# Graph attention in two layers: TensorE's order of a layer-0 step, with the values moved from its head to behind turn unit 1

## The edit

The order in which TensorE works through a step of layer 0 is changed; the operations, and the orders of the other engines, stay.

```diff
-    PE_ORDER = "V0 V1 V2 V3 S12 T0 T1 T2 S13 T3 T4 F T5 P S20 T6 T7 S21"
+    PE_ORDER = "T0 S12 T1 V0 V1 V2 V3 T2 S13 T3 T4 F T5 P S20 T6 T7 S21"

     ACT_ORDER = "C0 C1 O0 C2 C3 C4 C5 E0 C6 C7 E1"

     DVE_ORDER = "M0 M1 C1 M2 M3 F0 P0 C5 C6 C7"
```

## The program it belongs to

```python
def layer0(x1, x2, v, adj):              # 8 heads
    q = x1 by heads * 32 ** -0.5; k = x2 by heads; vv = v by heads
    scores = where(adj > 0, q @ k.T, -9e15)
    return softmax(scores) @ vv
def layer1(h, W, adj):
    Wh = h @ W.T
    sim = Wh @ Wh.T / (norms * norms.T + 1e-8)
    return softmax(where(adj > 0 or diagonal, sim, -inf)) @ Wh
x = layernorm(x + layer0(x, x2, v, adj))
x = layernorm(x + layer1(x, W, adj))
```

## The kernel as it stood

| | before |
|---|---|
| median of 3 runs | 808.41 us (805.15 to 809.56) |
| profiled execution: its own time | 807.29 us |
| profiled execution: span | 805.5 us |
| granted TensorE clock, mean | 0.982 |
| TensorE matmul busy | 748.8 us (93%) |
| TensorE weight loads busy | 589.8 us (73%) |
| VectorE busy | 613.0 us (76%) |
| ScalarE busy | 606.3 us (75%) |
| GpSimd busy | 179.6 us (22%) |

### One profiled run, no edit

How to read it: one execution, slowest core, us unless ns; L and a number is a source line. 1 busy time by engine, 2 the same in 40 slices (tenths; PEclk the granted TensorE clock), 3 DMA queues, 4 the chain that set the end, 5 groups by cost and what they waited for, 6 DMA issues and landing times. The chain is left out here.

```text
span 805.5 us, 16721 instructions
## 1 busy us (share of the span) xinstructions
PE 748.8 (93%) x6404; PEld 589.8 (73%) x6404; DVE 613.0 (76%) x1049; ACT 606.3 (75%) x926; POOL 179.6 (22%) x185
## 2 busy tenths in 40 slices
PE   4469899999999999999999999998869999999995
PEld 3357677777778777877787777776558888888885
DVE  5978899889889989898899898986554464454644
ACT  4438698899899989989889889996595655475551
POOL 3779910201100200110110000134821211121120
PEclk9889999999999999999999999999999999999998
DMA  9894305610420230240220220000000000000000
GB/s 275 251 253 161 119 2 131 132 27 9 90 38 15 64 70 14 55 80 14 55 53 14 54 54 1 2 2 2 0 1 1 2 27 1 1 27 1 27 1 27
DMA packets 61757, 43.27 MB, mean 54 GB/s; under 512 B 51696, under 2 KB 56048, under 8 KB 59632
## 3 DMA queue, kind: packets, MB, share of 16 engines
q1 hardware_dynamic: 59616, 41.95, 20.8%
q10 hardware_dynamic: 2064, 0.26, 0.3%
HBM read 25.43 MB, written 2.10 MB: 34 GB/s over the span
## 5 line engine op out<-in xcount | busy, mean ns | idle before, releaser
L590 PE MATMUL turn_ps<-ident,prob 128*128 128x128 f32 x2048 | 261.8, 274 | 0.1
L812 ACT ACTIVATE prob<-prob,neg_max 128x2048 f32<-128x2048 f32 x128 | 257.6, 2021 | 1.5 <-DVE neg_max L1004 1.5
L590 PEld LDWEIGHTS turn_ps<-ident,prob 128*128 128x128 f32 x2048 | 238.0, 142 | 26.7 <-issue 0.8
L820 ACT COPY pt<-turn_ps 128x512 f32<-128x512 f32 x360 | 194.1, 603 | 80.1 <-PE turn_ps L590 78.7
L570 PE MATMUL score_ps<-k_hl,q_hl 128*128 128x512 f32 x512 | 186.0, 445 | 22.4 <-DVE neg_max L1004 13.8
L1004 DVE CUSTOM_DVE_ANT_0 prob<-score_ps,mask,neg_max 128x1024 f32<-128x1024 f32 x128 | 164.4, 1284 | 34.0 <-PE score_ps L570 19.6
L1004 DVE CUSTOM_DVE_ANT_0 prob<-score_ps,mask 128x1024 f32<-128x1024 f32 x128 | 155.8, 1217 | 3.2 <-POOL mask L440 2.2
L638 PE MATMUL o_ps<-pt,raw_v 128*32 128x256 f32 x2048 | 127.7, 389 | 4.7 <-DVE pt L1031 4.7
L570 PEld LDWEIGHTS score_ps<-k_hl,q_hl 128*128 128x128 f32 x512 | 77.8, 192 | 55.8 <-DVE neg_max L1004 40.4
L1031 DVE COPY pt<-turn_ps 128x512 f32<-128x512 f32 x152 | 98.6, 685 | 15.5 <-PE turn_ps L590 13.1
L638 PEld LDWEIGHTS o_ps<-pt,raw_v 128*32 128x32 f32 x2048 | 60.5, 111 | 63.2 <-issue 32.2
(11 more groups left out here) (109 smaller groups left out, 566.1 us busy)
## 6 DMA issues: line engine op xcount, KB each, us to landing
adj_in<-in_adj SPq DMA_DIRECT2D x12, 1024.0 KB, 5.8
q_hl<-stage SPq DMA_DIRECT2D x56, 128.0 KB, 2.4
k_hl<-stage SPq DMA_DIRECT2D x56, 128.0 KB, 2.4
attn<-in_adj SPq DMA_DIRECT2D x4, 1024.0 KB, 7.4
raw_q<-in_x SPq DMA_DIRECT2D x8, 256.0 KB, 4.6
raw_v<-in_v SPq DMA_DIRECT2D x8, 256.0 KB, 3.4
x_raw<-in_x SPq DMA_DIRECT2D x1, 2048.0 KB, 8.4
raw_k<-in_x SPq DMA_DIRECT2D x7, 256.0 KB, 5.4
```

Source lines behind the costliest of these rows:

```text
L590: mm = pe.transpose(turn_ps[bank_of(s, u)][:, j * P:(j + 1) * P], prob[:, (s % 2) * QT + i, (g * TG + j) * P:(g * TG + j + 1) * P], ident[:])
L812: nc.scalar.activation(prob[:, slot, :], prob[:, slot, :], ACT.Exp, bias=neg_max[:, r, 1:2], scale=-1.0, accum_out=row_sum[:, r:r + 1]).th ...
L820: nc.scalar.copy(pt[:, g * TG:(g + 1) * TG, i * P:(i + 1) * P], turn_ps[bank_of(s, u)][:].rearrange("p (a b) -> p a b", a=TG)).then_inc(ac ...
```

## Measured

Slower: a run takes 10.3% more time than it did.

| | before | after |
|---|---|---|
| median | 808.39 us (4 runs) | 891.48 us (4 runs, 887.89 to 893.38) |
| ratio, 95% interval | | 1.103 (1.098 to 1.108) |
| profiled execution: its own time, span | 807.29 us, 805.5 us | 887.89 us, 886.1 us |
| 60 us to the end of layer 0 (mostly steps) | 60 to 560 us | 60 to 640 us |
| granted TensorE clock in that stretch | 0.99 | 0.99 |

A forecast was written before the change was run, and what follows sets the result against it. The prediction took TensorE to bound layer 0, with V filling a gap that VectorE's chain makes; 60 steps x 1.41 us = 85 us on 808 us gave 893 us, 8 in 10 between 862 and 914.

The forecast's parts named there:

- The step grows by V's 1.86 us less the 0.45 us of the next turn unit T0, which now stands in the gap: 1.41 us.: Layer 0, TensorE: V leaves a filled gap for the loop, T0 leaves the loop; each step grows by 1.41 us.
- S12 starts as long after T7 as before.: Layer 0, seam between steps: the chain T7, C7, M0, S12 keeps its length, about 2.45 us, while TensorE idles.
- It happens in some 60 steps: 85 us.: Layer 0: the 60 steps where S12 waits for M0 already each grow by 1.41 us, 85 us in all.
- The first steps: Start of layer 0: steps limited by loads and masks may hide a little of the loss; no size given.
- The chain T7, C7, M0 is what S12 waits for.: Layer 0 seam: VectorE copies T7 only after its end, then runs M0, which empties S12's score slot; about 2.45 us.
- T0, which waits for the exponential E0, still fits before S12.: Layer 0 seam: T0, some 0.45 us, waits for the exponential ending at 312.04 and still fits before 313.2.
- Idle gaps could lower the granted clock.: TensorE in layer 0: idle gaps could lower its granted clock, which would add time; no size given.
- VectorE catches up in the longer steps, and the time stays: Layer 0: M0 has ended when TensorE reaches S12; time stays about 806 us; chance within half a per cent 0.02.

## Looking back

### Why the prediction was right, and which of its terms missed

The forecast was 893 us; the kernel took 891.48 us, against 808.39 us. The cause is a filled gap that was emptied. Behind the last turn units T6 and T7 of a step (four transposes each), VectorE copies them out of PSUM (C6, C7) and only then runs the first mask pass M0 of the next step, which frees the score slot that TensorE's score unit S12 writes. From S21, the score unit behind T7, to S12 that takes 2.33 us, and before the change TensorE spent most of it on the values V, 1.86 us. The change puts V behind S12, so about 1 us of that time passes in idling, and V is then paid for in full.

- *The step grows by V's 1.86 us less the 0.45 us of the next turn unit T0, which now stands in the gap: 1.41 us.* Measured from S12 to S12: 7.94 to 9.34 us in a step that also turns an output (F), 7.40 to 8.82 us without, so 1.40 and 1.42 us. With the values moved and T0 left behind S12, so that nothing filled the gap, the step without F grew by 1.86 us and the kernel took 922 us; with two of the four values units left in the gap it took 840 us; with all four and T0 there, 807 us. The time follows what fills the gap.
- *S12 starts as long after T7 as before.* This missed by a little. From S21 to S12 the time fell from 2.50 to 2.33 us: before the change V, and not M0, ended last (S12 started 0.23 us after M0's end, now 0.07 us). From S12 to S13 it grew by 1.57 us, from 1.80 to 3.37, and not by 1.41: a turn unit in a row of three takes 0.41 us from start to start, T1 alone ahead of V takes 0.53. The two misses, -0.17 and +0.16 us, cancel. T0's 0.45 us was called a third of 1.47 us, which is 0.49; with T0 alone moved ahead of S12, S12 to S13 became 0.46 us shorter.
- *It happens in some 60 steps: 85 us.* 83.1 us were measured, as much as 59 times 1.41 us. The count came out partly by luck. It was read from waits of S12's weight load for M0, 29.0 us in 60 cases, but TensorE's matmuls for scores waited for M0 only 4.2 us, in 4 cases. And the steps do not add alike: at S12 of step 8 the changed kernel was only 1.2 us behind (114.25 against 113.08 us). The first steps, some of which take far longer in both kernels (step 2 takes 12.7 us in each), hide nearly all, as the prediction allowed. The next 54 steps added 75.7 us, 1.40 us each, and what follows some 4 us.
- *The chain T7, C7, M0 is what S12 waits for.* Right in the main: where VectorE ran M0 ahead of C6 and C7, the kernel with the values moved alone went from 922 to 836 us and the changed one from 891 to 843 us, 1.29 and 0.65 us of it in each of the 54 steps. The same order of VectorE in the kernel before took 818 us, 10 us more, and 0.34 us more a step. All three kernels with that order also came to step 8 sooner, by 8 us or more, for a reason that stays open, so not all of the gain is the chain's. T7 itself is not what VectorE waits for: in the trace of the kernel before C7 runs straight behind C6 and starts 0.2 us after T7's end. VectorE waits for T6 in some steps (12.7 us in 15 cases after the change), and in others its copies follow its earlier work almost without a break. That work begins with the mask pass M3, which in a step without F now waits 1.75 us for S13, where it waited 0.34.
- *T0, which waits for the exponential E0, still fits before S12.* It does, with little room. T0's matmuls wait 27.5 us for E0 in the changed kernel, where they had no such wait before; in one seam T0 starts at 349.50 after 0.87 us of idling, and S12 at 350.25, 0.07 us after M0's end. M0 comes last, so the sum holds, but E0's chain lies close behind it: with M0 early, 35 us of the 83 remained, and T0's wait for E0, 30.6 us, was the largest wait of TensorE's matmuls.
- *Idle gaps could lower the granted clock.* They did not: it was 0.99 in the steps before and after, and 1.00 in a stretch where TensorE was busy 17.68 of 20 us.
- *VectorE catches up in the longer steps, and the time stays* (the way to the other side): this did not happen. VectorE's share fell from 76% to 68%, but its time is lost ahead of M3, which waits for an S13 that V holds back: 100.4 us in 54 waits, where VectorE's waits for scores came to 19.9 us before. The copies and M0 come behind M3 in its order, as the prediction had said.

Why TensorE can't simply take V while it waits shows at the same seam of the changed kernel: with T0 waiting until 349.50 for E0, the first values unit stood behind it, though ScalarE's copies that it needs, of turn units 0 and 4, had ended at 346.53. The Trainium skill says in "TensorE: Matmul & The Clock Gate" (section "Step-by-step: what each phase is for") that matmuls stay in program order and that only weight loads are pulled ahead. The trace agrees: V starts at 351.34, behind S12 and T1, in the order that the program gives.

### What to carry to other kernels

When one engine is busy from end to end, ask for each block of its work which wait of another engine it hides, and not only what it waits for itself. A block that fills a wait in a loop costs next to nothing there; moved to another place of the loop, behind the wait, V cost its whole length. Places farther back in the step were not tried. How much a block hides is read from two timeline rows, the start of the last operation ahead of the gap and that of the waiter: 2.50 us with V between them, 2.33 us without. An order of one engine is tuned to the orders of the others: VectorE's order with M0 early saved 0.65 us a step beside the moved values and cost 0.34 us beside the old order. And an edit made to cut a chain is best read from the steps that have the chain: of the 48 us that VectorE's order saved in the changed kernel, 11.6 were gained before step 8.

### What the runs showed of the hardware

Idle gaps of 1.5 to 1.6 us in each step of 9 to 11 us hardly cost TensorE clock: with the values moved and nothing in the gap, the granted clock from 60 to 675 us was 0.98, against 0.99 in the steps before the change, so it was at the higher of its two levels (2.4 GHz) nearly throughout.
